# A graph-attention layer with residual and LayerNorm: masks by shift, another order of the start, paced transfers

### Which function is being tuned?

```python
# x (8, 2048, 256) f32, adj (8, 2048, 2048) int32 of 0/1; H = 4 heads, F = 64
Wh = (X @ W).reshape(B, N, H, F)
e_src = einsum('bnhf,hf->bnh', Wh, a_src); e_dst = einsum('bjhf,hf->bjh', Wh, a_dst)
e = leaky_relu(e_src[:, :, None, :] + e_dst[:, None, :, :], 0.2)
e = where(A > 0, e, -1e9)
alpha = softmax(e, axis=2)
x = layernorm(x + elu(einsum('bijh,bjhf->bihf', alpha, Wh)))
```

### What does the change do?

The code of an edge becomes 0x88 instead of 8, the sign pass writes a value whose bit pattern differs in both nibbles, one mask is the xor/and of two tensors as before, and the other is now that mask shifted right by 4. ScalarE's sign pass is PReLU with a scale of 2^-40 and a slope of 2^120 instead of Relu with a scale of 2^100. The sign buffers are released by `pos` alone. In the start the D chain, the exponentials and the first values come ahead of the first signs and masks; the second projection is kept in four passes of 4 blocks through four banks instead of eight through two. The three parts of the fold term lie on three partitions and are added by one matmul instead of three; the clearing matmuls are gone (the first matmul of a bank starts it). Adjacency, residual and s loads are issued only when earlier ones have landed. In the last unit, chunks 2 and 3 are done for the first four row blocks before the other four.

```diff
-ON_SCALAR = ((2, 3, 4, 4) + (4, 4, 4, 4) + (4, 4, 4, 3) + (4, 3, 4, 3) + (4, 3, 4, 3) * 4)
+ON_SCALAR = ((2, 3, 4, 4) + (4, 4, 4, 3) + (4, 4, 4, 3) + (4, 4, 4, 4) + (4, 4, 4, 4) + (4, 3, 4, 3) * 3)
...
-    BIG = float(2.0 ** 100)
+    EDGE = 0x88
+    SMALL = float(2.0 ** -40)
+    STEEP = float(2.0 ** 120)
...
-    NR2 = NJ // 2
+    R2 = 4
+    NR2 = NJ // R2
...
-            def load_adj(n):
+            def adj_landed(n):
+                sp.wait_ge(adj_loaded[n % ARING], 16 * (n // ARING + 1))
+
+            def load_adj(n, behind):
 
                 if n >= ARING:
                     sp.wait_ge(adj_coded, n - ARING + 1)
+                if n >= behind:
+                    adj_landed(n - behind)
...
-            load_res(0)
-            for n in range(NJ, NJ + ARING):
-                load_adj(n)
+            for i in range(NI // 2):
+                load_res(0, i)
+                load_adj(NJ + i, 1)
+                adj_landed(NJ + i)
             load_s(3)
-            load_res(1)
+            s_landed(3)
+            for n in range(NJ + NI // 2, NJ + ARING):
+                load_adj(n, 1)
+            for i in range(NI // 2):
+                load_res(1, i)
             load_s(4)
-            for n in range(NJ + ARING, NJ + 2 * ARING):
-                load_adj(n)
+            s_landed(4)
             load_s(5)
-            for n in range(NJ + 2 * ARING, 2 * NJ):
-                load_adj(n)
+            s_landed(5)
+            for n in range(NJ + ARING, 2 * NJ):
+                load_adj(n, 1)
...
                     act.wait_ge(pos_made, m - SRING + 1)
-                    act.wait_ge(neg_made, m - SRING + 1)
                 for i in range(lo, min(hi, ON_SCALAR[m])):
-                    a = act.activation(sign[:, m % SRING, i, :].bitcast(F8), s_bc[:, u % SBR, :], ACT.Relu,
-                                       bias=big_d[:, h, CJ * c + i:CJ * c + i + 1], scale=BIG, saturate=False)
+                    a = act.activation(sign[:, m % SRING, i, :].bitcast(F8), s_bc[:, u % SBR, :], ACT.Prelu,
+                                       bias=small_d[:, h, CJ * c + i:CJ * c + i + 1], scale=SMALL, alpha=STEEP,
+                                       saturate=False)
...
-                dve.tensor_tensor(words(pos[:, m % RING, :, :]), words(sign[:, m % SRING, :, :]),
-                                  words(adj_code[:, half, CJ * c:CJ * (c + 1), :]), ALU.bitwise_and
-                                  ).then_inc(pos_made, 1)
+                dve.scalar_tensor_tensor(words(pos[:, m % RING, :, :]), words(sign[:, m % SRING, :, :]), ONES,
+                                         words(adj_code[:, half, CJ * c:CJ * (c + 1), :]),
+                                         ALU.bitwise_xor, ALU.bitwise_and).then_inc(pos_made, 1)
 
             def neg_mask(m):
-                half, c = m // NCH // H, m % NCH
-                dve.scalar_tensor_tensor(words(neg[:, m % RING, :, :]), words(sign[:, m % SRING, :, :]), ONES,
-                                         words(adj_code[:, half, CJ * c:CJ * (c + 1), :]),
-                                         ALU.bitwise_xor, ALU.bitwise_and).then_inc(neg_made, 1)
+                dve.wait_ge(pos_made, m + 1)
+                dve.tensor_scalar(words(neg[:, m % RING, :, :]), words(pos[:, m % RING, :, :]), 4, ONES,
+                                  ALU.logical_shift_right, ALU.bitwise_and).then_inc(neg_made, 1)
...
@@ the order of ScalarE's start @@
-            keep_sbc(0)
-            keep_sbc(1)
-            signs(0)
             for b in range(2, NB1):
                 keep_proj1(b)
...
+            keep_sbc(0)
             act.wait_ge(factor_steps, 1)
             act.activation(edge[:, 0, :, :], shifted[:, :, :], ACT.Exp).then_inc(exps_made, 1)
             act.activation(edge[:, 1, :, :], shifted[:, :, :], ACT.Exp, scale=SLOPE).then_inc(exps_made, 1)
-            keep_proj2(0)
-            signs(1, 1, 2)
+            keep_sbc(1)
+            signs(0, 0, 1)
             first_highs(0, 0)
             first_highs(0, 1)
...
@@ the order of VectorE's start @@
             code(1)
-            dve.wait_ge(d_flipped, 1)
-            signs(0)
             code(2)
-            code(3)
-            pos_mask(0)
-            neg_mask(0)
-            code(4)
...
-            code(7)
+            dve.wait_ge(d_flipped, 2)
+            signs(0)
             first_lows(0, 0)
             first_lows(0, 1)
+            pos_mask(0)
+            code(4)
+            neg_mask(0)
+            signs(1)
...
-                return NJ + (0, 3, 6, 8, 10, 12, 14, NJ)[c]
+                return NJ + (0, 2, 4, 6, 8, 11, 14, NJ)[c]
...
@@ TensorE @@
             def add_fold(u, part, start):
 
-                for i in range(3):
-                    m = pe.matmul(bank_sums(u, part * SLOTS, (part + 1) * SLOTS, 1), one_row[0:1, :],
-                                  fold_part[0:1, i, u % H, :].unsqueeze(1).to_broadcast([1, SLOTS, C]),
-                                  start=start and i == 0, stop=False, skip_group_check=True)
-                return m
+                return pe.matmul(bank_sums(u, part * SLOTS, (part + 1) * SLOTS, 1), one_row[0:3, :],
+                                 fold_rows[:, u % H, :].unsqueeze(1).to_broadcast([3, SLOTS, C]),
+                                 start=start, stop=False, skip_group_check=True)
...
-                for part in range(2):
-                    clear(u, part)
-                    if u:
+                if u:
+                    for part in range(2):
                         add_fold(u, part, True)
-                    else:
-                        clear(u, 2 + part)
...
-            for m in range(NCH, M):
+            for m in range(NCH, M - 2):
                 chunk(m)
+
+            open_chunk(M - 2)
+            for it in range(SLOTS):
+                add_sums(M - 2, it)
+            open_chunk(M - 1)
+            for it in range(SLOTS):
+                add_sums(M - 1, it)
+            for m in (M - 2, M - 1):
+                for it in range(SLOTS, NI):
+                    add_sums(m, it)
```

More of the change, by code:

```diff
@@ L100, in gat_resnorm @@
         neg_d = sb("neg_d", [P, H, NJ], F32)
-        big_d = sb("big_d", [P, H, NJ], F32)
+        small_d = sb("small_d", [P, H, NJ], F32)
         top = sb("top", [P, H], F32)
@@ L120, in gat_resnorm @@
         one_row = sb("one_row", [P, P], BF16)
-        zeros = sb("zeros", [P, SLOTS * C], F16)
+        fold_rows = sb("fold_rows", [3, H, C], BF16)
+        fold_two = sb("fold_two", [3, 2, H, C], BF16)
         id32 = sb("id32", [P, P], F32)
@@ L160, in gat_resnorm @@
         D_spread = acc[:, NB1 - 1, last1 + P:last1 + P + H]
-        squares_spread = aux[:, 0, 0:H + NX]
+        squares_spread = acc[:, 3, PB * P1:PB * P1 + H + NX]
         sT_turned = aux[0:H * NJ, 0, 0:P]
+        proj2_bank = (4, 7, 6, 5)
         def bank_of(u, it, g):
@@ L223, in gat_resnorm @@
         d_flipped = sem("d_flipped")
-        big_made = sem("big_made")
+        small_made = sem("small_made")
         scaled_by_vector = sem("scaled_by_vector")
@@ L235, in gat_resnorm @@
         fold_added = sem("fold_added")
+        fold_placed = sem("fold_placed")
         sums_lifted = sem("sums_lifted")
@@ L282, in load_adj, with s_landed @@
                              ).then_inc(adj_loaded[n % ARING], 16)
+            def s_landed(u):
+                sp.wait_ge(s_loaded[u % SBR], 16 * (u // SBR + (u % SBR != 0)))
             def load_s(u):
@@ L292, in load_s, with load_res @@
                              ).then_inc(s_loaded[u % SBR], 16)
-            def load_res(half):
-                sp.dma_start(res[:, half * NI:(half + 1) * NI, :], x_tiles[:, half * NI:(half + 1) * NI, :]
-                             ).then_inc(res_loaded[half], 16)
+            def load_res(half, piece):
+                rows = slice(half * NI + 2 * piece, half * NI + 2 * piece + 2)
+                sp.dma_start(res[:, rows, :], x_tiles[:, rows, :]).then_inc(res_loaded[half], 16)
+                sp.wait_ge(res_loaded[half], 16 * (piece + 1))
             sp.dma_start(w_aug[:, :, SD:SD + D], w.rearrange("(c p) d -> p c d", p=P)).then_inc(w_loaded, 16)
@@ L305, in _ @@
             for n in range(8):
-                load_adj(n)
+                load_adj(n, ARING)
             sp.wait_ge(sT_kept, 1)
             sp.dma_start(s_rows.rearrange("h (t p) -> (h t) p", p=P), sT[:, :]).then_inc(s_stored, 16)
-            load_adj(8)
-            load_adj(9)
+            load_adj(8, 3)
+            load_adj(9, 3)
             sp.wait_ge(s_stored, 16)
+            for n in range(10, 13):
+                load_adj(n, 2)
             load_s(1)
-            for n in range(10, NJ):
-                load_adj(n)
+            for n in range(13, NJ):
+                load_adj(n, 2)
+            adj_landed(NJ - 1)
             load_s(2)
+            s_landed(2)
             sp.wait_ge(proj2_made, NR2)
@@ L357, in _ @@
             pool.memset(one_row[:, :], 1.0).then_inc(consts_made, 1)
```

(153 more changed lines are left out.)

12 lines of the change are left out of this document (3 added, 9 removed).

### What did one profiled run look like?

One profiled execution on the slowest core, in us unless ns is written; L12 is line 12 of the kernel. 1 busy time (PEld: TensorE's weight loads), 2 busy tenths in 40 slices (PEclk: granted clock), 3 DMA queues, 4 the chain that ended last, 5 costly groups with the idle time before them and its releaser, 6 DMA issues.

```text
span 216.8 us, 9374 instructions; the slowest of 8 cores (205.9 to 216.8 us)
## 1 busy us (share of the span) xinstructions
PE 184.6 (85%) x4324; PEld 168.3 (78%) x4324; DVE 171.5 (79%) x276; ACT 149.3 (69%) x183; POOL 14.6 (7%) x19
## 2 busy tenths in 40 slices
PE   7899689997767599999874899999999999999600
PEld 2396579996747599899674898999999899899600
DVE  0418979889999994799999934999999896590672
ACT  5168467989999999759929980299699799110031
POOL 2165100000000000000000000000400000000030
PEclk9999857999995879999969699999999999999975
DMA  4999779987999500000799920200004100000005
GB/s 90 316 265 297 224 224 170 300 286 213 279 247 264 191 6 3 3 3 3 224 270 262 321 101 8 94 3 6 3 5 145 55 6 3 3 5 6 3 0 193
DMA packets 10779, 27.64 MB, mean 127 GB/s; under 512 B 818, under 2 KB 5236, under 8 KB 10740
## 3 DMA queue, kind: packets, MB, share of 16 engines
q1 hardware_dynamic: 10740, 27.04, 43.1%
HBM read 24.91 MB, written 2.13 MB: 125 GB/s over the span
## 4 chain that ended last, share of the span: by engine, by line
PE 65%; DMA 14%; DVE 9%; issue 8%; ACT 1%; POOL 1%; POOLq 0%; SPq 0%; DVEq 0%
PE banks L986 59%; DMA adj_in<-adjT 10%; DMA xT_sb<-xT 4%; PE banks L964 3%; PE banks L926 2%; DVE adj_code L522 1%; PE banks L958 1%; DVE pos L552 1%; DVE neg L558 1%; DVE scaled L564 1%; DVE neg_d L636 1%; DVE val_rows L571 1%; DVE x_mean L718 1%; POOL rstd L349 1%; POOLq L74 0%
## 5 line engine op out<-in xcount | busy, mean ns | idle before, releaser
L413 ACT ACTIVATE sign<-s_bc,big_d 128x1024 fp8e4<-128x1024 f32 x114 | 120.2, 1136 | 0.0
L986 PE MATMUL banks<-val_rows,pos 128*128 128x65 f16 x2048 | 111.9, 197 | 8.3 <-issue 7.1
L986 PE MATMUL banks<-val_rows,neg 128*128 128x65 f16 x2048 | 111.6, 197 | 6.5 <-issue 6.3
L986 PEld LDWEIGHTS banks<-val_rows,pos 128*128 128x128 fp8e4 x2048 | 86.3, 100 | 10.9 <-issue 10.8
L986 PEld LDWEIGHTS banks<-val_rows,neg 128*128 128x128 fp8e4 x2048 | 86.4, 100 | 6.9 <-issue 6.9
L552 DVE TENSOR_TENSOR pos<-sign,adj_code 128x1024 int32<-128x1024 int32 x32 | 38.9, 1215 | 0.6 <-issue 0.5
L558 DVE SCALAR_TENSOR_TENSOR neg<-sign,adj_code 128x1024 int32<-128x1024 int32 x32 | 39.0, 1217 | 0.0
L522 DVE TENSOR_SCALAR adj_code<-adj_in 128x1024 uint8<-128x1024 int32 x32 | 22.1, 719 | 4.1 <-DMA adj_in<-adjT 4.1
L429 ACT ACTIVATE expo<-head 128x512 f32<-128x512 f32 x7 | 4.4, 629 | 29.2 <-DVE head L614 29.2
L349 POOL TENSOR_TENSOR rstd<-var_eps,minus_half 128x4 f32<-128x4 f32 (+1 forms) x3 | 4.8, 1589 | 179.3 <-DVE var_eps L752 179.3
L593 DVE TENSOR_TENSOR row<-banks,lift 128x520 f32<-128x520 f32 x7 | 4.9, 696 | 15.0 <-PE banks L986 15.0
(11 more groups left out here) (91 smaller groups left out, 114.7 us busy)
## 6 DMA issues: line engine op xcount, KB each, us to landing
adj_in<-adjT SPq DMA_DIRECT2D x32, 512.0 KB, 10.6
s_bc<-s_rows SPq DMA_DIRECT2D x7, 512.0 KB, 10.6
xT_sb<-xT SPq DMA_DIRECT2D x2, 1024.0 KB, 10.1
xT_sb<-x SPq DMA_DIRECT2D x2, 1024.0 KB, 14.4
out<-xT_sb SPq DMA_DIRECT2D x4, 256.0 KB, 2.4
out<-xT_sb SPq DMA_DIRECT2D x2, 512.0 KB, 3.3
w_aug<-w SPq DMA_DIRECT2D x1, 256.0 KB, 3.0
s_rows<-sT SPq DMA_DIRECT2D x1, 32.0 KB, 3.5
```

Of the source, the lines that this page charges most:

```text
L413: a = act.activation(sign[:, m % SRING, i, :].bitcast(F8), s_bc[:, u % SBR, :], ACT.Relu, bias=big_d[:, h, CJ * c + i:CJ * c + i + 1], sca ...
L986: i = pe.matmul(slot_of(u, it, g), mask[:, m % RING, k, it * P:(it + 1) * P].bitcast(F8), val_rows[:, u % H, g, j, lo:lo + C], start=False ...
```

### How long did it take before?

| | |
|---|---|
| median of 2 runs | 217.44 us |
| profiled execution, its own time | 218.59 us |
| its span, slowest core (all cores) | 216.8 us (205.9 to 216.8) |
| granted TensorE clock, by core | 0.910 to 0.952 |
| TensorE matmul busy | 184.6 us (85%) |
| VectorE busy | 171.5 us (79%) |
| ScalarE busy | 149.3 us (69%) |
| sign passes on ScalarE | 114 of 1136 ns |
| chain that ended last | PE 65%, DMA 14%, DVE 9%, issue 8% |

### What was predicted before the run?

It took TensorE to set the time in the second half and late masks from busy VectorE and ScalarE to starve it earlier: 217.4 - 7 - 3 - 3 = 204.4, perhaps 1 us back for loads, so 205.5 us, range 200 to 212.5.

### Faster or slower?

New time over old: 1.082, so slower.

The changed kernel takes 235.21 us (median of 11 runs, 234.41 to 241.16) against 217.4 us before (10 runs). The ratio is 1.082, with a 95% interval of 1.078 to 1.087: slower by 17.8 us, where 205.5 us was forecast. The profiled execution has a span of 232.2 us on its slowest core, core 2, and all eight cores take 224.5 to 232.2 us. So it isn't one core or one die.

A forecast was written before the change was run, and what follows sets the result against it.

The forecast's parts named there:

- the single-outstanding adjacency loads may give back 1 us: Adjacency loads issued with one outstanding: may give back 1 us, moving the forecast from 204.4 to 205.5 us.
- The rival named as strongest: Steep PReLU dearer than Relu's 1.14 us, or table loads around exponentials: about 222 us; slower by over 2% given 0.06.
- The shorter second mask: Second mask pass on VectorE, one tensor source instead of two: from 1.22 towards 0.69 us, some 0.5 us a chunk.
- the moved sign passes: In units 3 and 4 VectorE gives four sign passes of 0.74 us to ScalarE, taking 3 us from VectorE.
- 7 us between 100 and 140 us: Gain where masks come too late for TensorE: VectorE relieved of 4.5 and 3 us, so TensorE should be fed.
- 3 us more between 50 and 85 us: Gain where ScalarE's signs end only 1 to 3 us ahead of the mask: one sign fewer and a shorter start.
- The first chunk starts no earlier: At the start: no earlier first chunk, since its signs now stand behind the exponentials.
- The openings: Two clears and six fold matmuls become two: 0.6 us a unit, 3 us over the TensorE-bound units.
- The tail: After the last matmul: gains next to nothing, the last row group's chain still follows it and VectorE's order is unchanged.

### Why was the prediction wrong?

**The main cause: the waits for landings.** The change lets SyncE issue a load only when the one before it (in the first half the one two or three before it) has landed. On the kernel before, that queue alone took 237.6 us against 220.5 us on the same chip (+7.8%), and the whole change measures +8.2%. With the waits taken out of the changed kernel, and the new order of its loads left as it is, it took 213.8 us against 222.2 us on that chip. With the whole old queue put back it took 215.1 us against 220.5 us, and with the waits kept in the first half only 218.6 us. So it is the waits, most of all those of the second half, and not the order of the loads, the mask passes or the start.

**The step that failed.** The prediction gave the transfers one clause: "the single-outstanding adjacency loads may give back 1 us". With the other waits for landings they cost 17 us (237.6 - 220.5). The error was to take transfers as something that runs in the shade of TensorE. The sum could have been made beforehand. The page of before shows 256 KB of weights landing in 3.0 us and 512 KB of the output in 3.3 us, and slices with several transfers in flight at 260 to 320 GB/s. A 512 KB transfer alone therefore takes more than 3 us, and one after the other they bring 512 KB per 3.6 to 4.6 us as the chain of the changed kernel shows, some 140 GB/s. In the second half ten adjacency blocks had to follow each other in that way, behind four residual pieces and two s loads of 3.2 to 5.9 us each: 65 us of transfers in one chain, from 96 to 161 us, of which the ten adjacency blocks take 39 us. TensorE uses those ten blocks within three chunks of 4.3 us, 13 us. From 120 to 160 us it did 356 matmul records where 1180 fit and where the kernel before did 1109.

The Trainium skill, on its page "DMA: Bandwidth & Descriptors" under "Anatomy of one DMA — SWDGE (gpsimd) path", gives a DMA a fixed part of about 2.0 us, most of it the receipt of the last byte, and a part by size. Its fit makes an estimate of 3.2 us for 512 KB; the trace has 3.6 to 4.6 us, on the hardware queue, with eight cores loading at the same time. Here the measurement decides, and it makes pacing dearer than the fit does.

**The rival named as strongest was the wrong one.** The prediction's way to a slower kernel was that the steep PReLU might cost ScalarE more than Relu, or load a table around each exponential. A PReLU pass takes 1134 ns against Relu's 1136 ns, and ScalarE loads one table in the whole run.

**The shorter second mask: the duration was right, its worth was not.** The pass that makes it was put at 0.69 us instead of 1.22 us and measured 0.69 us. The Trainium skill says, on "VectorE: DVE Perf Modes" under "What auto-detection actually checks", that an operation with a single source may run in a mode of two elements a cycle if source and destination are in SBUF and their outer dimensions are even or equal; the trace agrees: 0.69 us with one tensor source against 1.22 us with two, at the same size. But from it and the moved sign passes I took 7 us between 100 and 140 us, and 3 us more between 50 and 85 us from one sign pass fewer and a shorter start. With the old queue in place, VectorE was indeed relieved: from 20.0 of 20 us busy, between 100 and 120 us, down to 15.7 to 17.6 on the eight cores. TensorE had 378 to 462 records in that stretch, against 336 to 486 before: no more (378 to 452 on the four cores of the eight with a granted clock above 0.9). By 140 us it had done 2274 to 2560 matmuls with masks on the eight cores, against 2230 to 2560 before, so neither the 7 us nor the 3 us shows. Making the pass long again (17 us more of VectorE) moved the median by 2.7 us inside overlapping ranges, and giving the sign passes back to VectorE changed nothing beyond the spread (215.4 us, 0.970 of its kernel before, against 0.976). What held TensorE between 100 and 140 us instead was not isolated. ScalarE was now busy all 20 us from 100 to 120 us, and VectorE waited 1.0 to 5.1 us for adjacency between 100 and 140 us, where before only one core had such a wait, of 0.2 us. The mistake was to read a busy VectorE as the limit without asking how far the next one was: from 100 to 120 us the transfers were already at a DMA share of 0.80 to 1.02 on all cores of the kernel before.

**"The first chunk starts no earlier" was wrong.** The reason given was that its signs now stand behind the exponentials. But the first chunk starts at 28.7 to 30.2 us on the eight cores instead of 30.5 to 33.5 us, 2.6 us earlier by the medians. The exponentials ahead of the signs didn't delay it, because the D chain, which finds the largest d, came so much sooner: its last matmul ends at 22.1 us instead of 28.4 us on the slowest cores. In the changed kernel this head start was spent at 50 to 60 us, where chunk 3 waited for its adjacency (43 records where 295 fit). It would have been spent without the waits too: with the old queue the cores had done 493 to 523 matmuls with masks by 60 us, and the kernel before 456 to 547.

**The openings were worth more than the 0.6 us a unit put down.** An opening is what TensorE does between two units, two clears and six fold matmuls before and two fold matmuls now. In the chain it takes 1.21 us in the kernel before and 0.33 us in the changed kernel. That is 0.88 us a unit, or 17.82 against 16.94 us from unit to unit.

**The tail was right.** It was put at next to nothing. From the last row group's first VectorE pass to the end it takes 12.5 us in both kernels. The first four rows are ready 4.1 us ahead of the last ones instead of 2.1, and nothing uses that, since VectorE's order puts the rest behind the last rows' passes.

**What stays open.** Without the waits the changed kernel came out 2.4 to 3.8% below the kernel before by medians, but the one interval (0.964 to 1.013) holds 1. That the other parts are a gain is likely and not shown. Which waits of the second half cost most, those behind the residual and s loads or those behind the adjacency blocks, was not taken apart.

### What carries over to other kernels?

Before a wait for a landing is put in front of a load, price the chain it makes: transfers that follow, times the latency of one, against the time in which their data is used; here ten times 3.9 us against 13 us. A chain of waits that turned from TensorE to DMA while the DMA share fell to 0.4 was here a lack of transfers in flight, not of bandwidth. And when the busiest engine is relieved, count on the gap to the next limit, not on the time saved.

### What did the runs show of the hardware?

Under pacing each adjacency transfer landed in a median of 5.4 us instead of 10.6 us, and yet fewer bytes moved: 115 GB/s from 50 to 80 us against 213 GB/s in the kernel before, and 217 GB/s with a median of 10.1 us once the waits were taken out. A short landing time was no sign of a fast stage. TensorE's granted clock followed its idleness: from 120 to 160 us in the changed kernel, with TensorE busy 16 of 40 us, the mean is 0.75, so a part of the stretch went by at 1.2 GHz and the rest at 2.4 GHz; from 160 to 220 us, when it was fed again, it is 1.00, the upper level throughout. PReLU took ScalarE as long as Relu, 1134 against 1136 ns for 128x1024 f32.
